# Graph attention phase: broadcast weights read from PSUM, first edge remainder made earlier

**Trace summary.** How to read it: one execution, slowest core, us unless ns; L and a number is a source line. 1 busy time by engine, 2 the same in 40 slices (tenths; PEclk the granted TensorE clock), 3 DMA queues, 4 the chain that set the end, 5 groups by cost and what they waited for, 6 DMA issues and landing times.

```text
span 9013.3 us, 305648 instructions
## 1 busy us (share of the span) xinstructions
PE 6906.8 (77%) x103650; PEld 5781.3 (64%) x103650; DVE 6381.2 (71%) x24634; ACT 3131.0 (35%) x7461; POOL 6481.6 (72%) x6813
## 2 busy tenths in 40 slices
PE   3545544544588899888888898988888898898887
PEld 2444444444477777777757777777766777777774
DVE  7777777777767666676667666666766666767776
ACT  3444444444233333333333333333333333333333
POOL 5777777777277777777747777777766777777773
PEclk8666666666566656666676656566767656656677
DMA  4222222222111111111111111111111111111111
GB/s 69 42 42 42 41 42 43 43 41 41 40 37 36 36 36 36 36 37 36 36 34 36 37 36 36 36 36 36 37 32 41 36 36 36 36 36 37 36 37 46
DMA packets 423383, 349.00 MB, mean 39 GB/s; under 512 B 243053, under 2 KB 301325, under 8 KB 423055
## 3 DMA queue, kind: packets, MB, share of 16 engines
q0 software_dynamic: 212992, 220.23, 12.5%
q1 hardware_dynamic: 210319, 127.86, 5.5%
HBM read 307.59 MB, written 40.00 MB: 39 GB/s over the span
## 4 chain that ended last, share of the span: by engine, by line
PE 34%; POOL 31%; issue 17%; DVE 11%; ACT 3%; DMA 2%; DVEq 2%; ACTq 0%; POOLq 0%; SPq 0%
POOL rows_raw L455 31%; PE ps L916 12%; PE ps L875 8%; PE ps L912 7%; PE ps L891 4%; ACT hot_t L677 3%; DVE ps L1318 2%; DVE shared L1271 2%; DVE agg_raw L1282 1%; DMA rows_raw<-x_ext,idx 1%; DVE shared L1270 1%; PE ps L827 1%; DVEq L1356 1%; PE ps L813 1%; PE ps L800 1%
## 5 line engine op out<-in xcount | busy, mean ns | idle before, releaser
L455 POOL DMA_INDIRECT rows_raw<-q_table,idx x4992 | 4738.3, 949 | 1549.3 <-issue 1502.7
L1282 DVE TENSOR_TENSOR agg_raw<-agg_raw,ps 128x128 f32 x4992 | 1411.0, 283 | 1484.4 <-PE ps L875 959.8
L916 PE MATMUL ps<-shared,hot_t 128*128 128x64 bf16 x29952 | 2301.2, 228 | 0.0
L912 PE MATMUL ps<-w_e,edge_f 51*128 51x64 bf16 x14976 | 1573.9, 224 | 780.8 <-ACT hot_t L677 773.5
L455 POOL DMA_INDIRECT rows_raw<-x_ext,idx x1664 | 1657.9, 996 | 582.1 <-issue 582.1
L875 PE MATMUL ps<-shared 128*128 128x64 bf16 x29952 | 1891.5, 230 | 18.1 <-DVE agg_raw L1282 17.0
L916 PEld LDWEIGHTS ps<-shared,hot_t 128*128 128x128 bf16 x29952 | 1567.8, 118 | 389.4
L875 PEld LDWEIGHTS ps<-shared 128*128 128x128 bf16 x29952 | 1713.4, 126 | 20.8 <-DVE agg_raw L1282 20.4
L677 ACT COPY hot_t<-ps 128x512 bf16<-128x512 bf16 x2496 | 1398.5, 590 | 853.5 <-PE ps L891 851.9
L912 PEld LDWEIGHTS ps<-w_e,edge_f 51*128 51x128 bf16 x14976 | 848.7, 109 | 1220.4 <-ACT hot_t L677 857.4
L1271 DVE TENSOR_SCALAR shared<-iota,relc 128x256 bf16<-128x256 bf16 x5016 | 1490.3, 297 | 0.0
(11 more groups left out here) (167 smaller groups left out, 4945.4 us busy)
## 6 DMA issues: line engine op xcount, KB each, us to landing
rows_raw<-q_table,idx POOLq DMA_INDIRECT x4992
edge_f<-e_parts SPq DMA_DIRECT2D x312, 192.0 KB
rows_raw<-x_ext,idx POOLq DMA_INDIRECT x1664
e_parts<-x_t_raw SPq DMA_DIRECT2D x104, 192.0 KB, 2.1
x_t_raw<-in_edge_t SPq DMA_DIRECT2D x104, 128.0 KB
q_table<-shared SPq DMA_DIRECT2D x75, 128.0 KB, 2.0
idx<-in_src_cols SPq DMA_DIRECT2D x416, 8.0 KB
x_ext<-xs_t SPq DMA_DIRECT2D x2, 1617.0 KB, 20.1
```

Of the source, the lines that this page charges most:

```text
L455: nc.gpsimd.indirect_dma_start(dest[:, b, t, :], None, table, IndirectOffsetOnAxis(ap=idx[:, b, t:t + 1], axis=0)).then_inc(s, 16)
L912: nc.tensor.matmul(o, edge_f[0:KE, b, h * H + t, :], w_e3[0:KE, s, :], start=(s == 0), stop=False)
L916: last = nc.tensor.matmul(o, hot_t[:, p % 2, tt, j * PART:(j + 1) * PART], win[:, H * (q % 2) + t, j * PW + s * D:j * PW + (s + 1) * D], s ...
L1282: v.tensor_tensor(a, a, agg_slot(tau)[:, :, 0:D], ALU.add).then_inc(s_acc, 1)
```

**Timings so far.**

- median of 3 executions: 9010.29 us (9009.61 to 9038.52)
- the profiled execution: 9015.15 us, its span 9013.3 us
- busy, share of the span: PE 77%, PEld 64%, DVE 71%, ACT 35%, POOL 72%
- gathers of the first phase (L455 from `x_ext`): 1664, busy 1657.9 us, idle before them 582.1 us
- gathers of the later layers (L455 from `q_table`): 4992, busy 4738.3 us, idle before them 1549.3 us

**Reference program.**

```python
el = z @ attn_l
er = z @ attn_r
e = leaky_relu(el[src] + er[dst], negative_slope=0.2)
m = segment_max(e, dst)
ex = exp(e - m[dst])
den = segment_sum(ex, dst)
rst = segment_sum(z[src] * (ex / den[dst])[:, None], dst)
x = layernorm(x + elu(rst))
# then three layers of relu(concat(x[dst], x[src], edge_attr) @ msg_w + msg_b), summed over dst,
# with an update matmul after each, and a second residual and layernorm
```

**Modification.** The multiplication by the weights takes its second operand from PSUM, where TensorE put it, and no longer from the SBUF copy `w_col`; the copy is still made, since other instructions use it. The first remainder of the edge attributes (`e_rest`) is made ahead of VectorE's wait for the gathered rows, and no longer after the two scans.

```diff
@@ -1041,6 +1041,9 @@
                     ch.mark(v.tensor_scalar(resc_col[:, :], first_hot[:, b:b + 1], -1.0, 1.0, ALU.mult, ALU.add))
                     if prev:
                         edge_lo(i2, b - 1)
+                    dve.wait_ge(s_ehi, i2 + (b + 1))
+                    v.tensor_tensor(e_rest[:, b, :], e_in[:, b, :], e_out[:, b, 0, :], ALU.subtract
+                                    ).then_inc(s_erest, 1)
 
                     dve.wait_ge(s_rows0[b], i * (16 * K) + 16 * K)
                     dve.wait_ge(s_er, i16 + (8 * b + 8))
@@ -1066,9 +1069,6 @@
                     v.tensor_tensor_scan(bwd[:, ::-1], same[:, 1:PART + 1][:, ::-1], e_row[:, ::-1], -BIG,
                                          ALU.min, ALU.max).then_inc(s_ends, 1)
 
-                    dve.wait_ge(s_ehi, i2 + (b + 1))
-                    v.tensor_tensor(e_rest[:, b, :], e_in[:, b, :], e_out[:, b, 0, :], ALU.subtract
-                                    ).then_inc(s_erest, 1)
                     if prev:
                         part_lo(i2, b - 1)
 
@@ -1111,7 +1111,7 @@
                     ch.link(v.scalar_tensor_tensor(resc_col[:, :], misc(b)["resc"], first_hot[:, b:b + 1],
                                                    resc_col[:, :], ALU.mult, ALU.add))
                     v.tensor_tensor(weighted, rows0[:, b, :, 1:D + 1],
-                                    w_col[:, b, :].unsqueeze(2).to_broadcast([PART, K, D]), ALU.mult
+                                    misc(b)["w_t"].unsqueeze(2).to_broadcast([PART, K, D]), ALU.mult
                                     ).then_inc(s_wf, 1)
 
                     blk = load_blocks(dve, regs, block_row, (i * 2 + b) * K, 1)[0]
```

**Outcome.** New time over old: 0.9924, so faster.

The kernel after the change takes 8942.95 us in the median (8936.74 to 8967.19, 5 executions), before 9009.61 us (8998.67 to 9038.52, 5 executions): ratio 0.9924, 95% interval 0.9909 to 0.9938.

The account below looks back on a forecast made before the run. The prediction took GpSimd's back-to-back gathers to bound the first phase. It summed its terms to 0.28 us for each of 104 blocks, 29 us, giving 8981 us, between 8945 and 9013 us.

Parts of the forecast that it names:

- What bounds the phase: First phase: GpSimd's 1664 gathers come one after the other, busy 1657.9 us; taking 0.39 us off VectorE's chain is worth nothing.
- What moves the end: First phase: the gathers' length, about 87 us of it stretching, read as GpSimd held while VectorE reads SBUF twice.
- The remainder's term: Behind the second scan: moving the remainder out takes away about half of 0.57 us stretching per block.
- The multiplication's term: At the multiplication's end: reading the weights from PSUM frees the 0.1 us by which a gather is stretched.
- The slower side: After the remainder: work 0.3 us earlier covers a gather's start, 0.5 us more per block, 9062 us; chance of slower 0.08.

**Why the prediction was wrong in size and right in cause.**

The change saved 0.63 us of gather time in each of 104 blocks (65.7 us in all), and the forecast had 0.28 us. Two terms of its sum were too small: what the remainder costs in its old place, and what the multiplication costs.

**What bounds the phase: right.** The claim was that GpSimd issues the gathers of the first phase back to back and that VectorE's own time is worth nothing there. With an instruction of 0.38 us added to the changed kernel behind the scans, one operand of it in PSUM, VectorE's chain is as long as before the change; the kernel took 8934.61 us, ratio 0.9923 to the kernel before, and the change itself has 0.9924. So the 0.39 us by which the move shortens the chain behind the rows bought nothing. Nor does it cost anything that the moved remainder waits for ScalarE in its new place, 69.4 us in all, since in each of the 104 blocks it still waits for the rows after that. Of the waiting the prediction gave one block's 3.49 us as each block's; the mean is 3.9 us (405.0 us over 104 blocks). The bound is no longer quite clear of VectorE: before the change no gather waits for the multiplication to free a buffer, after it 15 of 1664 do, for 4.6 us in all.

**What moves the end: right.** The main cause of the gain is that gathers are no longer held up by VectorE instructions that read both operands from SBUF. The 1664 gathers of the first phase are busy 1592.2 us instead of 1657.9, 65.7 us less, and the kernel is 67 us faster (9009.61 to 8942.95). The extra instruction just named, with its second operand in SBUF instead of PSUM, all else alike, raises the gathers' busy time from 1588.1 to 1627.0 us and the kernel's from 8934.61 to 8966.39. This was argued from coinciding times before; the pair of runs shows it. The page "SBUF — State Buffer" of the Trainium skill, section "Who interferes with whom", says that a VectorE instruction with two inputs in SBUF contends with a GpSimd instruction that reads SBUF, since the second input uses a read interface that the two share. By that rule the operand's place decides and not the duration, and the trace agrees: the multiplication takes 1.23 us either way, and a gather that starts 0.55 us into it takes 1.49 us with both operands in SBUF (remainder moved, multiplication as before) and 0.94 us with one in PSUM. That the gather's read is that of its indices fits the early moment at which it is sensitive, but no run here tested it.

**The remainder's term: too small.** The prediction took half of the stretching at the remainder's old place away, 0.28 us for each block, since it held the scan and the low part, which stay, to be causes too. Without the remainder ahead of them they are not: after the change 73 gathers start under the scans, and none takes more than 0.95 us. To price each part, the time of every stretched gather above 0.945 us was put down to the VectorE instruction that ends 0.81 us before the gather does. Before the change 91 gathers ended late behind the remainder, or behind the small instruction of the low part that is lined up after it and has two SBUF operands as well, for 49.4 us in all (0.47 us for each of 104 blocks); after it 1.3 us are left at the remainder's new place. Against that, the low part of the edge attributes now meets more gather starts, 7.1 us instead of 1.5.

**The multiplication's term: too small, and not in the sum.** It was priced at 0.1 us for a block, from one gather of 1.04 us, and then the total of 0.28 us, 29 us, did not even hold it. One block is no sample: in 80 or so blocks the gather starts at the end of the multiplication and loses about 0.1 us, but in 19 it starts at its beginning and loses 0.85 to 1.05 us. All in all 27.3 us were lost there, 0.26 us for each block. With the PSUM operand alone nothing is lost there any more; the gathers are then busy 34.0 us less and the kernel's ratio is 0.9975. The 34.0 us are more than 27.3, since the loss at the remainder fell by 12.0 us too and that at the low part of the edge attributes grew by 5.9.

**The slower side: real, but covered.** The prediction named the danger that the earlier multiplication would cover a gather's start. With the move alone, the multiplication still reading SBUF twice, this happens: the loss behind it grows from 27.3 to 43.6 us, and the run has ratio 0.9975, gathers busy 31.3 us less. In the change the PSUM operand takes the danger away, which the prediction should have seen as following from its own reading. The single effects on busy time, 34.0 and 31.3 us, add up to about the 65.7 us of both. They need not, because each moves the chain and with it what the other meets.

**What to carry to other kernels.**

Where GpSimd issues indirect DMAs without a pause, compare their mean duration with the median and take the difference times the count (here 0.052 us x 1664 = 87 us) as what VectorE's SBUF reads may cost, and see which VectorE instruction ends just ahead of each late one. Take one of two SBUF operands from PSUM if it lies there anyway: here the multiplication took 1.23 us either way, and the gathers were freed. Price such a collision over all its occurrences, never from one pass, because its size depends on where in the instruction the gather starts (0 to 1.05 us here).

**What the runs showed of the hardware.**

- A gather is sensitive only at its start. If it starts under the multiplication of the gathered rows by the weights, both from SBUF, it ends 0.81 us behind the end of the multiplication, at whatever point of it it starts (only near its very end does the gather keep its 0.94 us); if it started 0.06 us or more ahead of it, it keeps its 0.94 us although the two overlap for most of a microsecond.
- The other way round nothing is held: before the change, in all 104 blocks, the multiplication starts 0.03 us behind the end of the instruction before it and takes 1.23 us, also where a gather started 0.3 us ahead of it. The page "SBUF — State Buffer" of the Trainium skill, section "SBUF: two separate sides", says that whichever of the two instructions starts first gets the pair of SBUF interfaces that the two engines share for its whole length, and that the other blocks fully. For a gather that starts second the trace agrees, as it ends 0.81 us behind the multiplication; for a multiplication that starts second it does not.
- An instruction that stands directly behind another one, with no wait still open, holds gathers from earlier than its shown start. The same remainder shows it in its two places. Before the change, directly behind the scans, it stretches each of the 79 gathers that start up to 0.5 us ahead of it, to between 1.06 and 1.76 us. After the change it stands behind a wait of its own, and the 50 gathers that start up to 0.5 us ahead of it all take 0.94 or 0.95 us. An instruction added directly behind the scans in the kernel after the change does the same with both operands in SBUF: a gather that started 0.36 us ahead of it took 1.67 us, and one that started 0.33 us ahead of it took 0.94 us where one operand came from PSUM. It looks as if VectorE takes hold of the path for the lined-up instruction while the one before it runs; the rows show when gathers are held and not by what.
- The one-hot instructions, with one operand in SBUF and their result in SBUF, seem to hold gathers too, but briefly: 127 gathers for 7.6 us in all after the change, 0.06 us each. This rests on the matching of ends alone, and no run isolates it; of the accumulating instructions that alternate with the one-hots, with one operand in PSUM, at most one stands behind a late gather.
